# Four-layer graph network: reordered pieces and projections in the second layer

## What was changed

In the pair loop, `fill(q)` moves from behind `multiply1(q)` to behind the following odd tile's `turn1`. ScalarE takes the result of a piece one tile later, ahead of `take_inv`, and VectorE adds a skip tile one pair later. In the row-tile loop `project_h2(t-2)` comes ahead of `turn_x2(t-1)`, and ScalarE's `degree(t)` ahead of the copy of turned X. VectorE's pad clears move from ahead of the batch norm's scale to behind it. In the fourth layer a load of values waits for all three stores of its head.

```diff
             def values_load(n, p):
-                sp.wait_ge(value_out, 16 * (3 * n + p + 1))
+                sp.wait_ge(value_out, 16 * (3 * n + 3))
...
                 eye(i)
                 place1(i)
+                if i % 2 == 0 and i >= 4:
+                    take_fill(i // 2 - 2)
                 if i % 2 == 0 and i >= 2:
                     take_inv(i // 2 - 1)
-                if i % 2 and i >= 3:
-                    take_fill(i // 2 - 1)
             take_inv(N1 // 2 - 1)
...
+                if t < T:
+                    degree(t)
                 if 1 <= t <= T:
                     act.wait_ge(xt_turned, T + t)
                     act.activation(XT[:, :, TP * (t - 1):TP * t], bank_B[(t - 1) % 2].rearrange("p (c n) -> p c n", c=FC)[:, :, 0:TP], ACT.Copy).then_inc(xt_placed, 1)
-                if t < T:
-                    degree(t)
...
                 ins.then_inc(acc_taken, 1)
-                what, k = fill_of(q)
+                what, k = fill_of(q - 1)
                 if what == "skip" and k % 2:
...
             take1(N1 // 2 - 1)
 
-            dve.wait_ge(acc_taken, A1 + N1 // 2)
-            for i in range(2):
-                dve.memset(strip_p[i][96:128, :], 0.0)
-            dve.memset(vh[96:128, T - 1, :], 0.0).then_inc(pads_cleared, 1)
             mean = moments[:, 0:FC, 0]
...
             loops(0)
+            dve.wait_ge(acc_taken, A1 + N1 // 2)
+            for i in range(2):
+                dve.memset(strip_p[i][96:128, :], 0.0)
+            dve.memset(vh[96:128, T - 1, :], 0.0).then_inc(pads_cleared, 1)
             dve.wait_ge(skip_added, T)
...
                 turn1(i)
                 if i % 2 == 0 and i >= 2:
                     multiply1(i // 2 - 1)
+                if i % 2 and i >= 3:
                     fill(i // 2 - 1)
             multiply1(N1 // 2 - 1)
...
                 if t < T:
                     turn_back(t)
+                if t >= 2:
+                    project_h2(t - 2)
                 if 1 <= t <= T:
                     turn_x2(t - 1)
-                if t >= 2:
-                    project_h2(t - 2)
```

## The program it belongs to

```python
# second layer: L1_gnn
identity = x @ W_skip + b_skip
h = (x @ W_gat).reshape(N, H, C)                 # H = 8, C = 64
e = leaky_relu(a_src[src] + a_dst[dst])          # slope 0.2
alpha = segment_softmax(e, dst)
out = segment_sum(alpha[:, :, None] * h[src], dst).reshape(N, 512) + gat_bias
out = (out - out.mean(0)) * rsqrt(out.var(0) + EPS) * gamma + beta
x = layernorm(x + gelu(out) + identity)
# third layer: L2_gnn
h = x @ W.T + b
out = segment_sum(norm[:, None] * h[row], col)   # norm from the degrees
x = layernorm(x + relu(out))
# fourth layer: 4 blocks of conditioned norm, 4-head sparse attention, norm, MLP
```

## Baseline

| | before |
|---|---|
| runs, median (lowest to highest) | 2888.51 us (2886.42 to 2893.43) |
| profiled execution / its span | 2893.09 us / 2891.0 us |
| TensorE matmul busy | 2718.2 us (94%) |
| VectorE busy | 1597.6 us (55%) |
| ScalarE busy | 1106.6 us (38%) |
| chain that ended last | PE 90%, ACT 4%, DVE 3%, issue 2% |
| granted TensorE clock, mean | 0.978 |

### One profiled run, no edit

One profiled execution on the slowest core, in us unless ns is written; L12 is line 12 of the kernel. 1 busy time (PEld: TensorE's weight loads), 2 busy tenths in 40 slices (PEclk: granted clock), 3 DMA queues, 4 the chain that ended last, 5 costly groups with the idle time before them and its releaser, 6 DMA issues.

```text
span 2891.0 us, 39479 instructions
## 1 busy us (share of the span) xinstructions
PE 2718.2 (94%) x15773; PEld 1687.4 (58%) x15773; DVE 1597.6 (55%) x2613; ACT 1106.6 (38%) x1482; POOL 114.9 (4%) x96
## 2 busy tenths in 40 slices
PE   8989999988788679999999999999999999999999
PEld 5779444467766434566654566654566654566654
DVE  8673777538788535454543454543454543454543
ACT  2233554337777631344411344411344411344411
POOL 0000000010000000100010100010100010100010
PEclk9989999989999899999999999999999999999999
DMA  5254121101111300465800565800565800565802
GB/s 169 60 157 122 44 72 60 59 19 36 33 36 42 108 19 25 127 144 133 190 15 16 136 142 133 190 15 16 135 143 133 190 15 16 136 142 133 190 1 71
DMA packets 179482, 261.84 MB, mean 91 GB/s; under 512 B 26251, under 2 KB 128906, under 8 KB 176880
## 3 DMA queue, kind: packets, MB, share of 16 engines
q1 hardware_dynamic: 178493, 258.30, 34.9%
q10 hardware_dynamic: 816, 1.12, 0.1%
HBM read 224.94 MB, written 34.44 MB: 90 GB/s over the span
## 4 chain that ended last, share of the span: by engine, by line
PE 90%; ACT 4%; DVE 3%; issue 2%; DMA 0%; DVEq 0%; SPq 0%; ACTq 0%
PE psA L1742 12%; PE psC L1758 7%; PE psB L1788 6%; PE psB L1758 5%; PE psB L1776 5%; PE psC L1715 5%; PE psD L1715 5%; PE psB L1570 3%; PE psB L1523 3%; PE psA L1523 3%; PE psA L1694 3%; PE psC L1846 2%; PE psD L1846 2%; PE psC L1523 2%; PE psD L1523 2%
## 5 line engine op out<-in xcount | busy, mean ns | idle before, releaser
L849 ACT ACTIVATE MP<-MP,cols 125x1250 f32<-125x1250 f32 x160 | 214.0, 1338 | 429.4 <-DVE cols L1262 429.4
L1758 PE MATMUL psC<-MP 32*128 32x320 f32 (+1 forms) x1280 | 370.6, 438 | 6.7 <-DVE MP L1274 6.7
L1758 PE MATMUL psB<-MP 32*128 32x290 f32 (+3 forms) x2560 | 370.6, 428 | 0.0
L1758 PE MATMUL psD<-MP 32*128 32x320 f32 (+1 forms) x1280 | 370.6, 438 | 0.0
L1758 PEld LDWEIGHTS psB<-MP 32*128 32x128 f32 (+1 forms) x2560 | 292.6, 186 | 11.7
L1274 DVE STREAM_TRANSPOSE MP<-MP 128x1280 f32<-128x1280 f32 x160 | 241.4, 1509 | 60.7 <-PE psB L1758 60.7
L1758 PEld LDWEIGHTS psC<-MP 32*128 32x128 f32 (+1 forms) x1280 | 233.4, 187 | 52.7 <-issue 21.6
L1262 DVE CUSTOM_DVE_ANT_0 MP<-psA,OT 125x1250 f32<-125x1250 f32 x107 | 156.2, 1460 | 193.7 <-PE psA L1742 192.9
L854 ACT ACTIVATE MP<-MP,cols 125x1250 f32<-125x1250 f32 x160 | 214.0, 1338 | 89.7 <-DVE cols L1267 89.7
L1758 PEld LDWEIGHTS psD<-MP 32*128 32x128 f32 (+1 forms) x1280 | 233.4, 187 | 0.0
L1788 PE MATMUL psB<-XT,WS 128*128 128x512 f32 (+1 forms) x576 | 216.4, 518 | 4.0 <-ACT MP L844 4.0
(11 more groups left out here) (308 smaller groups left out, 4624.6 us busy)
## 6 DMA issues: line engine op xcount, KB each, us to landing
OT<-mask_dram SPq DMA_DIRECT2D x107, 546.9 KB
MP<-value_dram SPq DMA_DIRECT2D x128, 256.0 KB, 6.8
MP<-mask_dram SPq DMA_DIRECT2D x53, 546.9 KB
MP<-in_spline_w SPq DMA_DIRECT2D x18, 1024.0 KB, 4.9
value_dram<-VH SPq DMA_DIRECT2D x32, 256.0 KB, 3.7
MP<-value_dram SPq DMA_DIRECT2D x64, 128.0 KB, 5.0
WS<-in_m_w SPq DMA_DIRECT2D x8, 1024.0 KB, 10.3
OT<-mask_dram SPq DMA_DIRECT2D x107, 63.5 KB
```

The lines of the kernel that those rows point to most:

```text
L849: act.activation(p, p, ACT.Exp, bias=own(shift2, i), scale=-1.0, accum_out=own(den2, i)).then_inc(exped, 1)
L1758: mm = pe.matmul(strip_ps[a_][:, 0:T * w], values4[32 * a_:32 * a_ + rows, block, :], p[32 * a_:32 * a_ + rows, :, c, 32 * k:32 * k + w], ...
```

## A guess before measuring

With TensorE's wait for ScalarE's psB copy gone, TensorE's busy time and VectorE's work were to limit a pair. Savings 22 (pair loop) + 1.6 (tail) + 12 (row tiles) = 35.6 us gave 2853 us, range 2843 to 2868.

## Measured

The edit saved 1.8% of the run time.

The changed kernel took 2836.48 us (median of four, 2836.18 to 2839.79) against 2889.37 us before: 52.9 us less, ratio 0.9818 with a 95% interval of 0.9806 to 0.983. The forecast was 2853 us with a range of 2843 to 2868: the direction held, but the gain was one and a half times the forecast one.

The account below looks back on a forecast made before the run.

Parts of the forecast that it names:

- What bounds the pair afterwards: Second layer's pair loop: VectorE's work, 7.7 us with a skip add, 7.4 on average late, about 6.5 early.
- the size of the early pairs: Second layer's pair loop, pairs with an H piece: period 7.4 us, 0.7 us saved in each of 15.
- The late pairs: Second layer's pair loop, pairs with a skip piece: period 8.2 us, 0.7 us saved in each of 20.
- imperfect overlap: Pair loop: a deduction that takes the summed saving from 24 us to 22.
- The tail of the loop: Behind the pair loop: moved clears give about 2.3 us, the last skip add costs 0.7, net 1.6 us.
- The row-tile loop: Projection stage: previous tile's projection fills TensorE's 2.11 us wait; about eight tiles save some 1.6 us each, 12 us.
- the last tile: End of the row-tile loop: about 1 us of copy is exposed, taken off that stage's gain.
- The fourth layer: Last layer: value loads wait for the third store but are issued two tiles behind it, so 0.
- The way to the other side: VectorE keeps pairs at 8.2 us, projection copy delayed, value loads stall 16 heads: 2897 us; chance of slower 0.02.

## Review

### Why the prediction was right in kind and wrong in size

**Main cause of the gain.** The kernel went from 2889.4 to 2836.5 us, and most of it came from the second layer's pair loop: with its reordering alone the kernel took 2855.4 us, 34.0 us less. A turning is TensorE's transpose of a tile of scores into the PSUM tile psB, and the next one must wait until ScalarE has copied psB out. Before, TensorE finished the turning of an odd tile and had nothing to do until then; from 660 to 925 us those waits were 44.9 us, afterwards 14.8. With the filling piece behind the odd turning, TensorE works through the copy. The second part, the row-tile loop's projection put ahead of the next turning of X, took 14.2 us off by itself; the moved clears are worth 2.5.

The Trainium skill, page "Perfetto Trace Analysis", section "Matmuls", asks for independent groups in rotating PSUM banks so that ScalarE's or VectorE's evacuation of one lies beside the next group's matmuls. The trace agrees with its aim: here the bank of the turning stayed the same, and work for another bank put behind it took the 1.39 us wait out of the pair.

**What bounds the pair afterwards** was forecast as VectorE, and that held. With one more VectorE operation of 0.69 us in each pair the changed kernel took 2854.2 us, 17.7 us more (20.7 us in the loop by the trace). In the kernel before, cutting the skip add, by which VectorE adds the finished skip tile to X, from 512 columns to one changed nothing (ratio 0.9996), so the bound did move from the TensorE-ScalarE hand-over to VectorE. The same cut after the change shortened a pair from 7.63 to 7.11 us in the trace, but its median, 2835.0 us, is too near 2836.5 to count by itself.

**The step that failed: the size of the early pairs**, those whose filling piece is two blocks of H for later heads. The forecast took 72 TensorE records for such a pair and so a period of 7.4 us, and put VectorE's work in it at about 6.5; it let the period fall by 0.7 us, 10.5 us for 15 pairs. Both sizes were too small. A pair with an H piece has 20 records of turning, 4 of the inverse, 40 of the product and 16, not 8, of the piece, which is 80: 40/(388/80) = 8.25 us. VectorE's reciprocals in the trace before lie 8.26 us apart. VectorE's list of such a pair after the change takes 7.04 us (686.23 - 679.18 = 7.05); the forecast's own 7.7 us for a pair with a skip add, less 0.7 for the add, would have given 7.0. With the pairs of the batch statistics it is about 7.2 on average, so an early pair gave nearly 1.1 us and the 15 gave 16 us. TensorE's busy time of such a pair, forecast at 6.1 us, is 33.03/(388/80) = 6.8 us by the right count. Measuring the period between two like rows, instead of counting records in a window, would have avoided the first error.

**The late pairs**, whose piece is half of a skip projection, were forecast at 0.7 us each, 14 us for 20; they went from 8.23 to about 7.4 us on average, 0.8 us each, 16 us. The 2 us taken off for imperfect overlap was not lost there. What did not gain, and stood in no term, are the four pairs around the condition network: 37.8 us before, 38.5 after; TensorE now waits 8.1 us there for ScalarE's condition steps instead of 1.7. In all the loop was forecast at 22 us and gave 33.2.

**The tail of the loop** was forecast at 1.6 us net and gave 1.3: the moved clears brought 2.5 us, and the last skip add and piece cost 1.2.

**The row-tile loop** was forecast at 12 us and gave 16.2 in this pair of traces. The mechanism held: the projection now covers VectorE's normalization. The sizes were low at three places.

- A tile in the middle fell by 6.63 - 4.80 = 1.83 us, not 1.6. The five VectorE operations between a projection and the turning (0.69 + 0.59 + 0.07 + 0.66 + 0.46 = 2.47 us) left the path, while ScalarE's 0.60 us copy came onto it.
- The first projection starts 12.9 us behind the start of the GELU instead of 15.3, 2.4 us earlier, as it need not wait for the second tile's turning.
- In the profiled execution before, two tiles took 1.65 us more than the others at a granted clock of 0.72. In another execution of the old order without such a stretch the stage took 76.9 us instead of 79.7, and against that one the gain is 13.4 us.

The forecast took off 1 us for the last tile; from the start of the third last projection to that of the last one it was 8.96 us before and 9.62 after, so 0.7 us of it was lost. With this loop's reordering alone the kernel took 2875.2 us. With TensorE's order alone, ScalarE's left as it was, it took 2872.3 us at the same ratio, 0.9942, so TensorE's order gives the gain.

**The fourth layer** was forecast at 0, and the length from the third layer's aggregation to the end is 1826.0 us against 1826.1. No run changed the loads alone, and this length varied from 1822.4 to 1826.2 us over eight executions, so 0 is shown only to some 4 us.

**The way to the other side**, VectorE keeping the pair at 8.2 us because one pair had no gap in it, did not come: a gap-free list of one pair of the longer kind (7.7 us) left 0.5 us of the 8.2 us free, and the pairs between them left more.

The changed stages add up to 50.7 us, and the medians lie 52.9 us apart; the interval of the ratio is 49 to 56 us, so the 2.2 us between them need no cause.

### What to carry to other kernels

Where a pair of tiles has one piece of spare matmul work, put it behind the hand-over that has nothing else behind it, and then read the next bound from the other engine's own list of a pair: here it gave the new period to about 0.1 us (7.7 us read before the change, 7.63 after). Look at the pairs that are not like the others by themselves; here four of them gained nothing. Take periods from the start times of two like rows, not from record counts over a window. A serial step on VectorE between two TensorE steps of one tile is hidden by putting the previous tile's large matmul between them; the order on the engine with room could stay here. In the early pairs TensorE is now nearly as full as VectorE: its 95.90 us busy in 100 are, by an estimate, 95.90/(1114/80) = 6.9 us of the 7.04, so a shorter VectorE list alone could give little more there.

### What the runs showed of the hardware beyond that

The code ahead of the pair loop is the same in all of these kernels, yet its length differs: the first turning starts at 641.7 us before, 635.6 after, 639.6 with the pair loop alone, 639.8 with the row-tile loop alone, 635.9 with the additional VectorE operation and 646.1 in the kernel before without the skip add. Two windows, 600 to 640 us, before and after:

```profile
600.00:640.00 40.00, 35.96 (x178) 27.50 (x176) 12.85 (x26) 10.84 (x23) 12.27 (x10) 0.79 0.13 34
```

```profile
600.00:640.00 40.00, 31.09 (x185) 24.49 (x184) 16.60 (x30) 15.21 (x29) 13.49 (x10) 0.88 0.13 34
```

The granted TensorE clock is 0.79 in one and 0.88 in the other: in this stretch of short waits TensorE runs partly at the lower of its two levels (1.2 of 2.4 GHz), for a longer or shorter time in each execution. The same block of 32 small matmuls took 5.24 us before and 3.64 us after. At the start of that block the two executions were 1.3 us apart (610.71 and 609.41 us), and 6.1 us at the first turning. The Trainium skill, page "TensorE: Matmul & The Clock Gate", section "What's actually happening", says that the number of matmuls at the lower level varies from run to run of the same kernel. The traces agree, with 0.79 against 0.88 in the same code. So two profiled executions can differ by 6 us or more ahead of any change, and stages must be compared from a landmark behind it. The row-tile loop shows the same inside a changed stage: with the old order it lasted 79.7, 79.1 and 76.9 us.

The part behind the row-tile loop varied too, from 1822.4 to 1826.2 us over eight profiled executions, whose code there differs in nothing but which store a value load waits for. Why one execution gets the higher clock sooner was not tried.

Each fp32 matmul with a moving tile of 512 columns leaves two records of 0.43 us in the trace; each of the 125-column products and of the 128-column matmuls of an H piece leaves two as well, while a turning leaves one. The eight matmuls of an H piece counted once are the miscount in the forecast.
